# GpSimd in the edge stage keeps only the indirect DMAs; VectorE makes codes, first-row test and targets

## The edit

VectorE computes `code_in` and `hi_in` right after the edge columns, `firsts` right after `same` (in one instruction instead of two), and `target` ahead of the messages, where it waits on `added`. GpSimd's `codes` is gone and its `scatter` only waits and issues. ScalarE's `combined` waits on `added` instead of on `target_ready`, and VectorE's `same` no longer waits for `target_ready`.

```diff
@@ -659,33 +659,7 @@
             load(b, 1, False)
 
     def gpsimd(p):
-        def codes(b, par, first):
-
-            h = 2 * b + par
-            p.wait_ge(pairs_in[par], 16 * HG * b + 16 * HG)
-            if not first:
-                p.wait_ge(hot_ready, h - 1)
-                p.wait_ge(last_hot, h - 1)
-            p.sem_inc(passed, 1)
-            p.tensor_tensor(code_in[:, par, :, :], pair_in[:, par, :, :, 0],
-                            group_code[:, bass.ds(h * HG, HG)].unsqueeze(2).to_broadcast([P, HG, GT]), ALU.subtract)
-            p.tensor_copy(hi_in[:, par, :, :], pair_in[:, par, :, :, 1]).then_inc(code_ready, 1)
-
-        def scatter(h, par, first=False, fresh=False):
-
-            p.wait_ge(same_ready, h + 1)
-            if not fresh:
-                for g in range(2):
-                    p.wait_ge(added[g], (h - 1) * ADDS)
-            p.sem_inc(passed, 1)
-            p.tensor_scalar(firsts[:, par, :], count[:, par, :], 1.0, None, ALU.is_equal).then_inc(pool_half, 1)
-            p.wait_ge(pool_half, 2 * h + 1)
-            p.sem_inc(passed, 1)
-            p.tensor_tensor(firsts[:, par, :], firsts[:, par, :], cols(src_less, h), ALU.mult).then_inc(pool_half, 1)
-            p.wait_ge(pool_half, 2 * h + 2)
-            p.sem_inc(passed, 1)
-            p.tensor_scalar(target[0:TE, par, :], firsts[:, par, :], trash[0:TE, :], None, ALU.add
-                            ).then_inc(target_ready, 1)
+        def scatter(h, par, first=False):
             p.wait_ge(sum_sb, h + 2)
             p.wait_ge(target_ready, h + 1)
             for g in range(2):
@@ -700,21 +674,23 @@
         p.iota(hi_iota[:, :, :], [[1, TE], [0, HG * GT]], 0, 0, allow_small_or_imprecise_dtypes=True
                ).then_inc(iotas, 1)
         p.wait_ge(iotas, 1)
-        codes(0, 0, True)
-        codes(0, 1, True)
-        scatter(0, 0, True, True)
-        codes(1, 0, False)
-        scatter(1, 1, fresh=True)
-        with p.Fori(1, NB - 1) as b:
-            codes(b, 1, False)
+        scatter(0, 0, True)
+        scatter(1, 1)
+        with p.Fori(1, NB) as b:
             scatter(2 * b, 0)
-            codes(b + 1, 0, False)
             scatter(2 * b + 1, 1)
-        codes(NB - 1, 1, False)
-        scatter(NH - 2, 0)
-        scatter(NH - 1, 1)
         for g in range(2):
             p.wait_ge(added[g], NH * ADDS)
+
+    def codes(v, b, par, first=False):
+
+        h = 2 * b + par
+        v.wait_ge(pairs_in[par], 16 * HG * b + 16 * HG)
+        if not first:
+            v.wait_ge(last_hot, h - 1)
+        v.tensor_tensor(code_in[:, par, :, :], pair_in[:, par, :, :, 0],
+                        group_code[:, bass.ds(h * HG, HG)].unsqueeze(2).to_broadcast([P, HG, GT]), ALU.subtract)
+        v.tensor_copy(hi_in[:, par, :, :], pair_in[:, par, :, :, 1]).then_inc(code_ready, 1)
 
     def tensor(t):
         def transpose_attr(b, par, fresh=False):
@@ -845,9 +821,12 @@
             if i_to == HT:
                 m.then_inc(gate_sb, 1)
 
-        def combined(b, par):
-            a.wait_ge(sum_mm, 2 * b + par + 1)
-            a.wait_ge(target_ready, 2 * b + par + 1)
+        def combined(b, par, fresh=False):
+            h = 2 * b + par
+            a.wait_ge(sum_mm, h + 1)
+            if not fresh:
+                for g in range(2):
+                    a.wait_ge(added[g], (h - 1) * ADDS)
             a.activation(sums[0:TE, par, :, :], ps_sum[0:TE, 0:HT * (H + 1)]
                          .rearrange("p (i f) -> p i f", f=H + 1), ACT.Copy).then_inc(sum_sb, 1)
 
@@ -880,7 +859,7 @@
             soon = b + 1 < NB if isinstance(b, int) else True
             if not fresh:
                 a.wait_ge(slab_out[par], 16 * b + 16 * par)
-            combined(b, par)
+            combined(b, par, isinstance(b, int) and b == 0)
             if soon:
                 columns(b + 1, par)
             counted(b, par, 0)
@@ -938,12 +917,14 @@
             h = 2 * b + par
             if not first:
                 v.wait_ge(sum_mm, h - 1)
-                v.wait_ge(target_ready, h - 1)
             for i in range(HT):
                 m = v.scalar_tensor_tensor(same[:, par, i, :], src_keys[:, par, TE * i:TE * i + TE],
                                            src_c[:, bass.ds(h * HT + i, 1)], tri[0:TE, :], ALU.is_equal,
                                            ALU.mult, accum_out=count[:, par, i:i + 1])
             m.then_inc(same_ready, 1)
+            v.wait_ge(same_ready, h + 1)
+            v.scalar_tensor_tensor(firsts[:, par, :], count[:, par, :], 1.0, cols(src_less, h), ALU.is_equal,
+                                   ALU.mult).then_inc(first_ready, 1)
 
             v.wait_ge(z_mm, h + 1)
             for i in range(HT):
@@ -974,6 +955,7 @@
             v.tensor_tensor(adapt_cw[:, par, :], adapt[:, par, :], cols(cw_c, h), ALU.mult).then_inc(adapt_ready, 1)
             if par == 0 or not isinstance(b, int) or b + 1 < NB:
                 edge_columns(b + par, 1 - par)
+                codes(v, b + par, 1 - par, first and par == 0)
             v.tensor_tensor(hi_hot[:, par, 0:TE, :], hi_iota[:, :, :],
                             hi_in[:, par, :, :].rearrange("p k i -> p (k i)").unsqueeze(1)
                             .to_broadcast([P, TE, HG * GT]), ALU.is_equal)
@@ -981,6 +963,12 @@
                 m = code_rows(i)
             m.then_inc(hot_ready, 1)
 
+            v.wait_ge(first_ready, h + 1)
+            if not first:
+                for g in range(2):
+                    v.wait_ge(added[g], (h - 1) * ADDS)
+            v.tensor_scalar(target[0:TE, par, :], firsts[:, par, :], trash[0:TE, :], None, ALU.add
+                            ).then_inc(target_ready, 1)
             v.wait_ge(gate_sb, h + 1)
             for r in range(0, HT, RB):
                 n_r = min(RB, HT - r)
@@ -988,6 +976,8 @@
                 m = v.tensor_tensor(msg[:, par, r:r + n_r, 0:H], gate[:, par, r:r + n_r, :], rows_r[:, :, 0:H], ALU.mult)
             m.then_inc(msg_ready, 1)
         edge_columns(0, 0)
+        v.wait_ge(iotas, 1)
+        codes(v, 0, 0, True)
         half(0, 0, True)
         half(0, 1, True)
         with v.Fori(1, NB - 1) as b:
```

More of the change, by code:

```diff
@@ L619, in layer1_windows @@
      same_ready, msg_ready, sum_mm, sum_sb, target_ready, code_ready, hot_ready, count_mm, slab_sb, iotas,
-     passed, dve_half, pool_half, off_ready, last_hot) = (sem("w_" + n) for n in (
+     passed, dve_half, first_ready, off_ready, last_hot) = (sem("w_" + n) for n in (
          "attr_read", "attr_sb", "hid_mm", "hid_sb", "hi_ready", "dst_ready", "z_mm", "z_read", "rows_mm", "adapt_ready",
          "gate_mm", "gate_sb", "same_ready", "msg_ready", "sum_mm", "sum_sb", "target_ready", "code_ready", "hot_ready",
-         "count_mm", "slab_sb", "iotas", "passed", "dve_half", "pool_half", "off_ready", "last_hot"))
+         "count_mm", "slab_sb", "iotas", "passed", "dve_half", "first_ready", "off_ready", "last_hot"))
     added = [sem("w_added_low"), sem("w_added_high")]
```

## The program it belongs to

```python
# layer 0, for every edge (src, dst): H = 48, R = 40 radial values, 119 node types
gate = silu(edge_attr @ W1.T + b1) @ W2.T + b2
gate = gate + sum(emb[z[src]] * (emb[z[dst]] @ adaptW.T))      # adapt_logit
msg  = gate * h[dst] * (cw * mj)[:, None]                      # mj = node_mult[dst]
agg  = segment_sum(msg, src, N)
tot  = segment_sum(mj,  src, N)
h    = layernorm(h + agg / clip(tot, 1e-8, None)[:, None]) * gamma + beta
# layer 1: five steps over the same edges, with degree weights
m = segment_sum(w[:, None] * h[row], col, N);  h = 0.2 * m + 0.8 * x
```

## Baseline

| | before |
|---|---|
| time, median of three runs | 4767.2 us |
| profiled execution: its time / its span | 4767.75 / 4765.9 us |
| TensorE matmul busy | 3052.6 us (64%) |
| VectorE busy | 2392.9 us (50%) |
| ScalarE busy | 1860.6 us (39%) |
| GpSimd busy | 2822.5 us (59%) |
| indirect DMAs into msg_acc, issued / median time from issue to landing | 1600 / 4.3 us |
| stretch in which the edge stage repeats evenly | about 400 to 3,900 us |

### Its profile

The page is one execution under the profiler, slowest core; times in us unless marked ns, Lnnn a source line. Parts: engine busy times, 40 slices in busy tenths (PEclk is TensorE's granted clock), DMA queues, the critical chain, the costliest instruction groups (busy, mean ns, idle before and its releaser), DMA issues. The chain is left out here.

```text
span 4765.9 us, 85158 instructions
## 1 busy us (share of the span) xinstructions
PE 3052.6 (64%) x18617; PEld 2403.1 (50%) x18617; DVE 2392.9 (50%) x13395; ACT 1860.6 (39%) x4874; POOL 2822.5 (59%) x2673
## 2 busy tenths in 40 slices
PE   0136666666666666666666666666666620999999
PEld 0025555555555555555555555555555510666666
DVE  1536555655655565565556556555655635111110
ACT  0025545545555555555455455545555510000000
POOL 0627777777777777777777777777777730000000
PEclk9667777777777777777777777777778755999999
DMA  4645555555555555555555555555555532666666
GB/s 48 176 100 79 84 86 79 82 85 83 80 83 86 80 80 86 83 79 84 85 79 81 85 82 80 84 84 82 80 85 83 78 74 106 277 271 258 257 254 219
DMA packets 635836, 527.83 MB, mean 111 GB/s; under 512 B 465794, under 2 KB 624091, under 8 KB 625820
## 3 DMA queue, kind: packets, MB, share of 16 engines
q1 hardware_dynamic: 337820, 427.57, 29.3%
q0 software_dynamic: 235456, 47.11, 22.6%
q10 hardware_dynamic: 62501, 52.36, 3.3%
HBM read 423.83 MB, written 102.94 MB: 111 GB/s over the span
## 5 line engine op out<-in xcount | busy, mean ns | idle before, releaser
L696 POOL DMA_INDIRECT msg_acc<-sums,target x1600 | 2508.7, 1568 | 736.6 <-issue 396.0
L731 PE MATMUL ps_mlp<-attr_t,w_pair 80*96 80x500 f32 x400 | 395.3, 1092 | 1223.5 <-ACT attr_t L823 1223.5
L961 DVE TENSOR_SCALAR code_hot<-code_iota,code_in 128x400 bf16<-128x400 f16 x1800 | 481.9, 319 | 1376.0 <-POOL hi_in L672 1376.0
L731 PEld LDWEIGHTS ps_mlp<-attr_t,w_pair 80*96 80x96 f32 x400 | 78.7, 257 | 1273.8 <-ACT attr_t L823 1273.8
L779 PE MATMUL ps_count<-code_hot,hi_hot 128*126 128x400 bf16 x1800 | 648.7, 484 | 20.9 <-ACT slab L857 18.9
L851 ACT ACTIVATE sums<-ps_sum 125x392 f32<-125x392 f32 x200 | 99.5, 497 | 1383.9 <-POOL target L687 1376.1
L1609 PE MATMUL ps_prop<-chunk,y_parts 125*96 125x504 fp8e4 (+1 forms) x3000 | 622.4, 367 | 0.0
L779 PEld LDWEIGHTS ps_count<-code_hot,hi_hot 128*126 128x126 bf16 x1800 | 501.4, 315 | 238.3 <-issue 120.6
L843 ACT ACTIVATE gate<-ps_gate,adapt_cw,edge_cols 125x48 f32<-125x48 f32 x1600 | 493.4, 395 | 0.0
L1609 PEld LDWEIGHTS ps_prop<-chunk,y_parts 125*96 125x96 f16 x3000 | 361.2, 123 | 237.2
L943 DVE SCALAR_TENSOR_TENSOR same<-src_keys,edge_cols,tri 125x125 f32<-125x125 int16 x1600 | 448.2, 345 | 4.5
(11 more groups left out here) (184 smaller groups left out, 3982.1 us busy)
## 6 DMA issues: line engine op xcount, KB each, us to landing
chunk<-counts SPq DMA_DIRECT2D x55, 3150.0 KB, 10.0
dst_keys<-dst_rows SPq DMA_DIRECT2D x200, 250.0 KB
src_keys<-src_rows SPq DMA_DIRECT2D x200, 244.1 KB
hi_keys<-hi_rows SPq DMA_DIRECT2D x200, 244.1 KB
counts<-slab ACTq DMA_DIRECT2D x200, 200.0 KB, 5.6
attr<-in_edge_attr_dram SPq DMA_DIRECT2D x200, 156.2 KB
msg_acc<-sums,target POOLq DMA_INDIRECT x1600, 4.3
window<-node_parts SPq DMA_DIRECT2D x200, 126.0 KB
```

Source lines behind the costliest of these rows:

```text
L696: p.indirect_dma_start(msg_acc[i], bass.IndirectOffsetOnAxis(ap=target[:, par, i:i + 1], axis=0), sums[:, par, i, :], None, compute_op=ALU ...
L731: t.matmul(ps_mlp[0:2 * H, 0:HE // 2], w1_pair[:, :], attr_t[:, :], start=True, stop=True).then_inc(hid_mm, 1)
L961: return v.tensor_scalar(code_hot[:, par, i, :], code_iota[:, :], code_in[:, par, i // GT, i % GT:i % GT + 1], None, ALU.is_equal)
```

## Expected

The prediction took GpSimd's serial loop in the edge stage to set the pace: 17.72 - 14.97 = 2.75 us a half, times about 199 halves 547 us, so 4767 - 547 = 4220 us, range 4180 to 4310 us.

## Measured

Run time went down by 10.7%.

The kernel takes 4258.36 us at the median (4257.28 to 4259.83) where it took 4767.43 us: a ratio of 0.8933, with a 95% interval of 0.8921 to 0.8944. That is 509 us less. The profiled execution has a span of 4258.0 us.

A forecast was written before the change was run, and what follows sets the result against it.

The forecast's parts named there:

- The half goes from 17.72 to 14.97 us: Edge stage: with all but the issues off GpSimd, a half takes 14.97 us plus almost nothing, saving 2.75 us.
- 547 us: Edge stage: total saving forecast, 2.75 us a half times about 199 halves.
- the 14.97 us a half for the eight issues: GpSimd's edge loop: eight issues, each 1.567 us plus a gap of about 0.305 us, 1.87 us together.
- The other engines keep up with 15 us: Edge stage, busy per half: VectorE 11.3 us with four added short operations, TensorE 11.5 us, ScalarE 9.0 us.
- VectorE's new wait for landed DMAs: Ahead of the messages: met about 3 us into the next half's issues, some 6.5 us behind it, ending before GpSimd's need.
- The way to the slower side: Edge stage: new wait chains all engines, or denser VectorE work stretches issues; half 17.9 us, 4803 us; slower chance 0.03.

## Afterwards

### Why the prediction was right, and where its sum was short

**The cause.** In the edge stage GpSimd worked through a serial loop: eight issues, then codes, first-row test, targets, then a wait for ScalarE's copy of the sums. The only other engine whose work held it up was ScalarE, whose copy itself waited for GpSimd's targets. The change takes all but the issues out of it. The time between the last issue of a half and the first of the next fell from 3.08 to 0.30 us, 553 us over 199 halves, and the kernel fell from 4767.43 to 4258.36 us. That this loop, and not the long waits beside it, was the price, three runs show. With the codes alone moved to VectorE, which ends VectorE's 7 us wait for them, the kernel took 4717.65 us, 51 us less: the 0.32 us a half that they had in the loop make 64 us, and longer issues took 15 back. (VectorE's idle time moved, to 6.7 us a half for the gates, so this run alone shows only that the wait for the codes was not the price.) With everything but the codes moved it took 4417.61 us, 351 us less, although VectorE still waited 4.8 us a half for the codes. With one indirect DMA of eight left out of each half of the changed kernel it took 3961.94 us, 296 us less for 368 us of issues.

**The half goes from 17.72 to 14.97 us: nearly.** It went from 17.76 to 15.21 on the mean. The forecast of 4220 us was 38 us short, and what was missing is in the trace: 29 us in 14 pauses of GpSimd, one after every 112 indirect DMAs, and 17 us by which the issues together grew (2525.9 against 2508.7 us); the step between the halves gave 553 instead of 547 us, which makes up for a little of it. So the term that was mis-sized is the 14.97 us a half for the eight issues. The forecast took the length of an issue from the kernel before, as if it did not depend on what runs beside it, and took it that GpSimd can go on at that rate without an end. No run left out `hi_hot`, or spread the DMAs, in the full change, so its 17 and 29 us are read from its trace and not from an experiment on it.

**The other engines keep up with 15 us: right.** VectorE was forecast at 11.3 us a half and has 11.1. With seven of its nine code rows a half left out of the changed kernel, some 1.8 us of VectorE's work, the time moved by 6 us only.

**VectorE's new wait for landed DMAs is harmless: right.** It was put 3 us into the next half's issues, with 6.5 us behind it. In one half it ends 3.63 us behind the first issue, and the copy of the sums starts 6.25 us later, 5.27 us before it is needed. With seven DMAs a half this slack is nearly used up: GpSimd waits 106 us in all for the copies.

**The way to the slower side: partly there.** It had two halves, one chain of all engines (which did not come) and issues stretched by VectorE's work. The second is real, and with part of the change alone it wins: with only ScalarE's copy freed from the targets the kernel took 4789.86 us, 21 us more than before, though 107 us came off the loop. GpSimd's second issue of a half, 1.60 us before, lasted 2.02 us there, since it began while VectorE made `hi_hot` (a comparison of two operands in SBUF); with that comparison left out the same kernel took 4676.75 us, and with the code rows left out instead 4766.87 us. In the full change VectorE no longer starts from GpSimd's codes, the two do not keep step, and 87 of 1600 issues begin under `hi_hot` for 16 us in all, nearly all of it in 52 issues of 0.30 us each; in the kernel with the freed copy alone it is 197 issues and 93 us.

The Trainium skill, page "SBUF — State Buffer", section "Who interferes with whom", says that a VectorE instruction with two SBUF inputs contends with a GpSimd instruction that reads SBUF, and calls the shared pair of ports an exclusive lock. The trace agrees in this: `hi_hot` reads `hi_iota` and `hi_in` in SBUF, and issues that begin well under it are longer by nearly what is left of it (2.18 us instead of 1.55 where 0.75 us are left). That it is the reading of `target` in the issue that meets `hi_hot` is argued, not shown. A lock that whoever comes first holds to its end does not give all of the trace of the full change either: 15 issues that begin 0.02 us behind the start of `hi_hot` are not held up (1.55 to 1.57 us), while four that begin 0.07 us ahead of it take 2.43 to 2.77 us, up to 1.2 us more than usual, which is longer than the 0.93 us of `hi_hot` itself.

### What to carry to other kernels

Look for the engine whose instructions follow each other without a wait for another engine's own work, and count the steps of its loop; in this kernel a wait of 7 us on another engine was worth only what the awaited step took in that loop. When such a loop is shortened, the others fall into another phase against it: look in the trace for what now runs beside its instructions, since here a step shortened by 0.54 us a half (107 us) made issues longer by 131 us. Here it was cheaper to let VectorE start from something that does not keep step with GpSimd: the same comparison then fell under 87 issues instead of 197.

### What the runs showed of the hardware

- An indirect DMA's issue on GpSimd (125 rows of 196 bytes, 1.55 us) is held up when it begins while a two-operand comparison of VectorE (128x1500 bf16, 0.93 us) runs, and lasts up to 2.18 us. When the comparison began 0.07 us behind the issue's start, the issue took 2.43 to 2.77 us (four places in the kernel after); when it began 0.7 to 0.9 us behind, the issue took 0.1 to 0.2 us more than usual (58 places there). Code rows of VectorE (one operand, 128x400) running beside a whole issue left it at 1.55 us; left out of the kernel with the freed copy, they gave 0.08 us back in the third and 0.03 us in the fourth issue of a half. In the kernel with the freed copy single code rows took up to 0.62 us instead of 0.31, so there the two hold each other up in small pieces; which part of an issue is open to that, no run here shows.
- After each 112 indirect DMAs GpSimd makes one more issue and then pauses until the last of those 112 has landed: it goes on 0.39 us after that DMA's last semaphore increment, in 14 of 14 places. In the kernel before, the same places show no pause (1.93 us from first to second issue), because the 3.08 us between the halves had let those DMAs land, 0.67 to 1.96 us ahead of that second issue. In none of the kernels did it begin less than 0.39 us behind that landing. With seven DMAs a half the pauses keep to multiples of 112. The Trainium skill, page "DMA: Bandwidth & Descriptors", section "SWDGE vs HWDGE vs iDMA", has GpSimd append the descriptors of each DMA to rings in SBUF. A ring that is full after 112 DMAs and is reused only once drained would look like this; that is only argued here.
